# Cross attention of a Perceiver block: query heads side by side, maximum items around the sums, and passes written out

**Profiler page.** How to read it: one execution, slowest core, us unless ns; L and a number is a source line. 1 busy time by engine, 2 the same in 40 slices (tenths; PEclk the granted TensorE clock), 3 DMA queues, 4 the chain that set the end, 5 groups by cost and what they waited for, 6 DMA issues and landing times. The chain is left out here.

```text
span 1736.6 us, 28078 instructions
## 1 busy us (share of the span) xinstructions
PE 1512.9 (87%) x10425; PEld 727.2 (42%) x10425; DVE 1125.0 (65%) x2190; ACT 701.4 (40%) x839; POOL 522.1 (30%) x419
## 2 busy tenths in 40 slices
PE   4687875499999999999999999999999976889879
PEld 3345544233333333433433333333433343464747
DVE  7767785688657656666666566576575147667574
ACT  1444442044444444444444444444444410432334
POOL 5112223234524324224224234234231013313030
PEclk9898887599999999999999999999999998999899
DMA  6000000200000000000000000000000000000000
GB/s 119 1 1 1 0 1 20 64 11 11 10 21 11 10 21 11 10 21 11 11 20 11 20 11 11 21 11 10 23 10 1 11 7 6 1 1 13 7 0 13
DMA packets 36100, 24.81 MB, mean 14 GB/s; under 512 B 19208, under 2 KB 31120, under 8 KB 35984
## 3 DMA queue, kind: packets, MB, share of 16 engines
q1 hardware_dynamic: 34096, 23.09, 5.3%
q10 hardware_dynamic: 1888, 0.01, 0.1%
HBM read 21.65 MB, written 1.05 MB: 13 GB/s over the span
## 5 line engine op out<-in xcount | busy, mean ns | idle before, releaser
L1223 ACT ACTIVATE cross_expd<-banks 128x1024 f32<-128x1024 f32 x384 | 392.3, 1025 | 382.8 <-PE banks L1310 370.9
L1327 PE MATMUL banks<-cross_expd,keys 128*64 128x512 f32 (+1 forms) x1664 | 399.5, 604 | 5.3 <-PE banks L1259 4.0
L1310 PE MATMUL banks<-cross_q_hi,cross_ctx_T 64*128 64x512 f16 x1536 | 294.7, 380 | 12.8 <-issue 8.4
L1310 PE MATMUL banks<-cross_q_lo,cross_ctx_T 64*128 64x512 f16 x1536 | 292.9, 378 | 0.0
L1101 DVE TENSOR_REDUCE cross_part_max<-banks 128x1 f32<-128x512 f32 x256 | 175.4, 685 | 143.3 <-PE banks L1273 142.9
L882 POOL TENSOR_TENSOR keys<-keys,context_mean 128x832 f32<-128x832 f32 x32 | 51.7, 1616 | 543.0 <-DVE context_mean L910 543.0
L1102 DVE TENSOR_REDUCE cross_part_max<-banks 128x1 f32<-128x512 f32 x256 | 174.1, 680 | 0.0
L1327 PEld LDWEIGHTS banks<-cross_expd,keys 128*64 128x64 f32 (+1 forms) x1664 | 102.9, 136 | 165.0 <-issue 123.1
L1273 PE MATMUL banks<-cross_ctx_T,cross_q_hi 64*128 64x512 f16 (+1 forms) x1024 | 151.1, 333 | 14.9 <-DVE cross_part_max L1101 9.1
L1310 PEld LDWEIGHTS banks<-cross_q_hi,cross_ctx_T 64*128 64x128 f16 x1536 | 74.9, 94 | 184.8 <-issue 118.2
L1106 DVE TENSOR_REDUCE cross_part_max<-banks 128x2 f32<-128x512 f32 x128 | 87.6, 685 | 51.1 <-PE banks L1273 50.7
(11 more groups left out here) (246 smaller groups left out, 2195.0 us busy)
## 6 DMA issues: line engine op xcount, KB each, us to landing
keys<-in_ctx SPq DMA_DIRECT2D x32, 384.0 KB
prep_x<-in_x SPq DMA_DIRECT2D x4, 256.0 KB, 4.4
li_a<-in_L_xattn_a_li_w SPq DMA_DIRECT2D x4, 256.0 KB, 4.4
attended<-in_L_ffn_expert_w SPq DMA_DIRECT2D x1, 1024.0 KB, 8.0
cross_q_hi<-cross_max_rows SPq DMA_DIRECT2D x64, 2.0 KB
fin_x<-in_x SPq DMA_DIRECT2D x4, 256.0 KB, 3.0
out_x<-fin_acc SPq DMA_DIRECT2D x4, 256.0 KB, 2.3
keys<-in_ctx SPq DMA_DIRECT2D x32, 16.2 KB
```

Source lines behind the costliest of these rows:

```text
L1223: act.activation(expd[:, e:e + 2, 512 * (j % 2):512 * (j % 2) + 512], two, ACT.Exp, scale=SCORE_SCALE / QUERY_SCALE).then_inc(exp_done, 1)
L1310: last = nc.tensor.matmul(ps[:, SCORE + 2 * k + r, :], ctx_T[rows, slot_of(i), at:at + P], q[rows, slot_of(i), 512 * half:512 * half + 512 ...
L1327: last = nc.tensor.matmul(ps[CY * half:CY * half + CY, SUM, :], ctx_n[0:m, slot_of(i), j, :], expd[0:m, k, 512 * half:512 * half + 512], s ...
```

**Starting point.**

| what | value |
|---|---|
| the profiled execution's time | 1738.36 us |
| its span | 1736.6 us |
| PE busy, 1512.9 us | 87% |
| DVE busy, 1125.0 us | 65% |
| ACT busy, 701.4 us | 40% |
| POOL busy, 522.1 us | 30% |
| PE busy from 500 to 700 us, inside cross attention | 193.44 of 200 us |
| DVE busy there | 127.72 of 200 us |
| granted TensorE clock there | 1.00 |

**Task.**

```python
xn = _ln(x, lnx_g, lnx_b)              # [32, 64, 128]
yn = _ln(y, lny_g, lny_b)              # [32, 1601, 64]
q = jnp.einsum('bsc,hcd->bhsd', xn, wq)
k = jnp.einsum('btc,hcd->bhtd', yn, wk)
v = jnp.einsum('btc,hcd->bhtd', yn, wv)
a = jax.nn.softmax(jnp.einsum('bhsd,bhtd->bhst', q, k) * D ** (-0.5), axis=-1)
o = jnp.einsum('bhst,bhtd->bhsd', a, v)
```

**Patch.** The query item becomes "both": two items of a pair instead of four, each with heads of both halves of the partitions side by side in one bank. ScalarE and VectorE write its high and low parts to a small buffer, and eight DMAs for each pair copy them to both halves of the queries. The twelve maximum items of an item stand before and behind the sums, the two rest items in steps 3 and 7, "both" in steps 1 and 5, the rows in step 12 next to the turns. Mean and variance come at steps 2 and 6, between the early and the late item. The loops over passes are written out on every engine.

```diff
         first = turn + query + score[:6] + rest[:1] + [("turn2", 0), ("turn2", 1)] + rest[1:] + score[6:] + rows
...
             if ahead1:
-                for j, (m, late) in enumerate(((1, 0), (1, 0), (1, 1), (1, 0), (2, 0), (1, 0), (1, 0), (1, 0), (1, 0), (1, 0), (2, 0))):
-                    n = sum(len(t) for t in before + behind)
-                    before[j] += score[n:n + m]
-                    behind[j] += score[n + m:n + m + late]
-                before[11] += rows
+                at = iter(score)
+                for j in (0, 1, 2, 4, 6, 8, 10) if i % 2 else (0, 2, 4, 6, 8, 9, 10):
+                    before[j].append(next(at))
+                    if j in (2, 4, 6, 8, 10):
+                        behind[j].append(next(at))
+                before[3] += rest[:1]
+                before[7] += rest[1:]
+                before[12] += rows
             if ahead2:
                 if i % 2 == 0:
-                    behind[10] += turn + query[:1]
-                    before[12] += query[1:3]
-                    behind[12] += query[3:]
-                else:
-                    before[12] += turn
+                    before[1].append(both[0])
+                    before[5].append(both[1])
+                before[12] += turn
...
+                def place_queries(n, slot):
+
+                    sp.wait_ge(queries_ready, n + 1)
+                    for new, q in ((new_hi, q_hi), (new_lo, q_lo)):
+                        for r in range(2):
+                            for u in range(2):
+                                sp.dma_start(q[CY * u:CY * u + CY, slot:slot + 2, 512 * r:512 * r + 512], new[CY * r:CY * r + CY, :, :]).then_inc(queries_in, 16)
...
-                with sp.Fori(0, PASSES - 1) as g:
+                for g in range(0, PASSES - 1):
...
+                    elif kind == "both":
+
+                        dve.wait_ge(hi_done, ring.queries + 1)
+                        ring.queries += 1
+                        last = nc.vector.tensor_tensor(part_of(new_lo, item[1]), bank.rearrange("p (b n) -> p b n", b=2),
+                                                       part_of(new_hi, item[1]), ALU.subtract)
...
-                            if ahead2 and j == 1:
+                            for item in early:
+                                handle(ring, item, x, i)
+                            if ahead2 and j == 2:
                                 context.means(dve, x + 2, slot_of(i + 2))
-                            if ahead2 and j == 4:
+                            if ahead2 and j == 6:
                                 context.variances(dve, x + 2)
+                            for item in late:
+                                handle(ring, item, x, i)
...
+                    elif kind == "both":
+                        for q in range(4):
+                            for r in range(2):
+                                last = nc.tensor.matmul(bank[CY * r:CY * r + CY, :].rearrange("p (b q s) -> p q b s", b=2, q=4)[:, q, :, :],
+                                                        w["query_fold"][:, 8 * r + 4 * item[1] + q, 0, :],
+                                                        w["xqT"][:, x * S:x * S + 2 * S].rearrange("p (b s) -> p b s", b=2), start=True, stop=True)
...
+                            if i % 2 == 1 and j == 0 and early:
+                                pe.wait_ge(queries_in, (g * (HB // 2) + (i + 1) // 2) * 128)
```

More of the change, by code:

```diff
@@ L848, in __init__ @@
         self.parts = cut(3 + HB, 1).bitcast(F16).rearrange("p (v c) -> p v c", c=CY)
+        behind = flat[:, size * (4 + HB):size * (4 + HB) + HS].bitcast(F16).rearrange("p (v b n) -> p v b n", v=2, b=2)
+        self.new_hi, self.new_lo = behind[:, 0, :, :], behind[:, 1, :, :]
         self.ones = sb("ones", [P, TJ])
@@ L937, in cross_attention @@
         max_rows = sb("max_rows", [H // 2, P], F16)
+        new_hi, new_lo = context.new_hi, context.new_lo
         expd = sb("expd", [P, HELD, HS])
@@ L940, in cross_attention @@
         ring_filled, ring_done, hi_done = sem("ring_filled"), sem("ring_done"), sem("hi_done")
+        queries_ready, queries_in = sem("queries_ready"), sem("queries_in")
         max_ready, rows_ready, rows_in = sem("max_ready"), sem("rows_ready"), sem("rows_in")
@@ L959, in cross_attention @@
         query = [("query", k) for k in range(4)]
+        both = [("both", k) for k in range(2)]
         score = []
         for q in range(2):
-            score += [("long", k) for k in range(4 * q, 4 * q + 4)] + [("short", 4 * q), ("short", 4 * q + 2), ("rest", q)]
+            score += [("long", k) for k in range(4 * q, 4 * q + 4)] + [("short", 4 * q), ("short", 4 * q + 2)]
+        rest = [("rest", q) for q in range(2)]
         slots = lambda item: 2 if item[0] in ("long", "short") else 1
         rows = [("rows",)]
-        first = turn + query + score[:6] + [("turn2", 0), ("turn2", 1)] + score[6:] + rows
+        first = turn + query + score[:6] + rest[:1] + [("turn2", 0), ("turn2", 1)] + rest[1:] + score[6:] + rows
         def schedule(i, last):
@@ L972, in schedule @@
             if ahead1:
-                for j, (m, late) in enumerate(((1, 0), (1, 0), (1, 1), (1, 0), (2, 0), (1, 0), (1, 0), (1, 0), (1, 0), (1, 0), (2, 0))):
-                    n = sum(len(t) for t in before + behind)
-                    before[j] += score[n:n + m]
-                    behind[j] += score[n + m:n + m + late]
-                assert sum(len(t) for t in before + behind) == len(score)
-                before[11] += rows
+                at = iter(score)
[6 more added lines that the diff above has]
+                before[12] += rows
             if ahead2:
                 if i % 2 == 0:
-                    behind[10] += turn + query[:1]
-                    before[12] += query[1:3]
-                    behind[12] += query[3:]
-                else:
-                    before[12] += turn
+                    before[1].append(both[0])
+                    before[5].append(both[1])
+                before[12] += turn
             return list(zip(before, behind))
         ITEMS = sum(slots(item) for i in range(HB) for step in schedule(i, False) for item in step[0] + step[1])
-        QUERIES, FIRST = 4 * (HB // 2), sum(slots(item) for item in first)
+        QUERIES, FIRST = HB, sum(slots(item) for item in first)
         PASSES = B // HB
@@ L1001, in take, with part_of @@
                 return n
+        def part_of(new, k):
+            return new[:, :, 256 * k:256 * k + 256]
         def slot_of(x):
@@ L1027, in one_pass @@
                             context.load(sp, g * HB + (i + 2), slot_of(i + 2))
+                            if i % 2 == 0:
+                                place_queries(g * (HB // 2) + i // 2, slot_of(i + 2))
                         if not (last and i == HB - 1):
                             place_max(g * HB + (i + 1), slot_of(i + 1))
-                with sp.Fori(0, PASSES - 1) as g:
+                for g in range(0, PASSES - 1):
                     one_pass(g, False)
@@ L1072, in _ @@
                 one_pass(0, False)
-                with pool.Fori(1, PASSES - 1) as g:
+                for g in range(1, PASSES - 1):
                     one_pass(g, False)
@@ L1117, in take @@
                         dve.sem_inc(rows_ready, 1)
+                    if kind == "both" and item[1] == 1:
+                        dve.wait_ge(ring_done, ring.base + (n + 1))
+                        dve.sem_inc(queries_ready, 1)
                 def maxima(ring, x):
@@ L1122, in maxima, with handle @@
                     nc.vector.tensor_reduce(neg_max[:, :], part_max[:, :, :], AX.X, ALU.max, negate=True).then_inc(max_ready, 1)
+                def handle(ring, item, x, i):
+                    ahead = 2 if item[0] in ("turn", "both") else 1
+                    if item[0] == "rows":
+                        maxima(ring, x + 1)
+                    take(ring, item, x + ahead, slot_of(i + ahead))
                 ring = Ring(0)
@@ L1180, in _ @@
                 one_pass(0, False)
-                with dve.Fori(1, PASSES - 1) as g:
+                for g in range(1, PASSES - 1):
                     one_pass(g, False)
@@ L1198, in high, with high_both @@
                     act.copy(v, ps[:, RING + n % 3, :].rearrange("p (h b s) -> p h b s", h=4, b=2)).then_inc(hi_done, 1)
+                def high_both(n, base, k, m):
+                    act.wait_ge(ring_filled, base + (n + 1))
+                    if m:
+                        act.wait_ge(queries_in, 128 * m)
+                    act.copy(part_of(new_hi, k), ps[:, RING + n % 3, :].rearrange("p (b n) -> p b n", b=2)).then_inc(hi_done, 1)
                 def sums_out(x):
@@ L1229, in one_pass @@
                                 n = ring.take(item)
-                                if item[0] == "query":
-                                    high(n, ring.base, item[1], slot_of(i + 2))
+                                if item[0] == "both":
```

(9 more changed lines are left out.)

**Predicted.** The prediction took TensorE's own time to bound cross attention. Savings of 33 (queries), 20 (maximum items) and 6 us (loop) made 59 us, less 4 us for new waits, giving 1683 us, range 1660 to 1714.

**After the run.** Run time went down by 3.9%.

The changed kernel takes 1669.55 us (median of four runs, 1666.18 to 1671.7) against 1737.34 us before: ratio 0.9608, 95% interval 0.9591 to 0.9626, 67.8 us saved. The forecast was 1683 us, with 1660 to 1714 as its range. The profiled execution took 1666.18 us (span 1664.4 us).

A forecast was written before the change was run, and what follows sets the result against it.

The forecast's parts named there:

- TensorE bounds the stretch, and its waits are short: In cross attention TensorE was taken as the bound, its waits short and the other engines half busy; no size of its own.
- Queries: Cross attention's query matmuls: two 64-column heads side by side in one pass, from 69.9 to about 37 us, 33 us saved.
- Maximum items: Waits for VectorE's reductions at L1273 (14.9 us) and L1277 (12.9 us): about 20 of 27.8 us should go.
- Loops: The 8.4 us of "issue" in front of the scores (L1310): about 6 us should go.
- stall for code: Straight-line code stalling on its fetching, part of the feared case of 1750 us; chance of slower 0.09.
- New waits: 4 us given back, mainly fearing the maximum rows' wait, since they come one score step later.
- the feared late rows: Maximum rows land late and turns wait for GpSimd, over 2 us in each of 32 items; with code stalls, 1750 us.

**Why the prediction was right, and which terms were too small.**

The main cause of the 67.8 us is that TensorE's matmuls in cross attention got rid of two things: half of their time for the queries, about 32 us, and about 30 us around the maximum items. The larger part of the 30 us, some 20, were waits for VectorE's maxima; some 10 us were the small rest items, which had run alone and now run beside the scores (the split is an estimate, worked out below). Loops written out gave about 12 us more. Each was taken alone: with the old queries back the changed kernel took 1713.92 us in place of 1669.55 (44 us, of which 12 are that kernel's own wait), with the maximum items back in their old steps 1699.95 us (30 us), and the kernel before with nothing but its loops written out took 1727.19 us in place of 1738.88 (12 us). They add up to 74 us, a little over the measured saving; that their effects overlap is likely, but not shown. The new steps of the rows, of the turns and of mean and variance were not run alone.

- **TensorE bounds the stretch, and its waits are short: right in the first half only.** Its busy time fell by 49 us and the span by 72 us, while GpSimd's stayed at 522 to 523 us and VectorE's fell by 9 us. But VectorE, which the forecast counted among the half busy engines (127.72 of 200 us, 64%), set TensorE's pace as well: see the maximum items.
- **Queries, forecast 33 us: right in size, only half right in mechanism.** TensorE's time on them went from 69.9 to 32.9 us plus a first pair that stayed wide. The forecast put all of it on two heads running at the same time. With the eight matmuls of an item issued for one half and then for the other, they took 47.6 us and the kernel 1685.91 us: 64-wide weights, in two groups for a pair in place of three, save 18 us of 65.5, and alternating the halves 15 us more. The Trainium skill (TensorEngine Tiling (Array Packing), Performance Considerations) names 2× column tiling where the free dimension of the LHS, the stationary side, is 64. This trace agrees, 65.5 to 32.9 us for the same 15 pairs, but only with neighbours of different halves.
- **Maximum items, forecast 20 us: too small; measured 30 us.** The forecast took the idle time of two rows (14.9 + 12.9 us) as all that could go, and that step failed twice. First, those rows show too little. A float16 matmul of 512 columns is shown with 0.38 us, but where nothing waits the next starts 0.22 us after it, so each wait looks some 0.17 us shorter than it is: one rest started 0.38 us late, and its row showed 0.21. Of the 27.8 us only 11 went (16.4 + 0.1 are left), and one of the two rows even rose, while an item without queries became 1.3 us shorter (29.74 to 28.41 us from its first score to the next item's). Second, the forecast put nothing on the rests' own matmuls: ahead of the sums they took 0.21 us alone, and beside a score they cost some 0.04 us, by estimate 10 us for 62 rests.
- **Where the waits come from.** TensorE waits at VectorE's pace: its reductions (0.68 us for each bank) free the three banks. With the old steps and reductions over half of the columns the kernel took 1642.5 us, 57 us less than with the full ones, although TensorE did the same work; the idle time of the two rows fell by only 22.8 us of that. So these rows show less than half of such waits, and the new steps removed only a part of them. That this part comes near the 20 us that were forecast is luck. The Trainium skill (Perfetto Trace Analysis, Identifying the Most-Contended Engine) says that the matmul busy share is not a good measure of how close a kernel is to its limit (its roofline), because pipelined matmuls look smaller in the trace. These traces agree that the share misleads: with the old steps TensorE showed 871.45 of 900 us busy, 97%, and still each item became 1.66 to 1.80 us shorter with the shorter reductions. But here the matmuls look longer than they are, 0.38 us shown against 0.22 from start to start.
- **Which part of the new places did it.** Moving the two small rest items alone, in the kernel before, saved 13 us (1725.96 us); the next long item then waited, 0.49 us from its predecessor's start instead of 0.22. The rest of the 30 us goes with the long and short items, which now stand before and behind the 1.9 us of sums. That VectorE catches up during the sums is the likely reason, argued and not run alone.
- **Loops, forecast 6 us: too small; measured 12 us.** The forecast counted only the 8.4 us of "issue". The loop also lengthened each turn of the context: behind it TensorE sat idle 0.28 to 0.39 us, and 0.15 us with the loops written out. There TensorE waits on a count that the loop kept in a register; the trace put the idle time down to the turn's matmuls. No stall for code was seen.
- **New waits, forecast 4 us, and the feared late rows: about 6 us and no danger.** The wait for the DMA of the maximum rows rose from 3.1 to 4.9 us in all, and the turn of these rows waited 6.2 us for VectorE in place of 1.7. The copies of the queries (120 DMAs of 128 KB, 2.4 us from issue to landing) and GpSimd's later start delayed nothing that the list of TensorE's waits shows. What was not foreseen is that the first three items gained nothing (103.6 us before, 104.4 after); VectorE has extra work there.

Together the forecast gave 55 us; the two terms that were too small, by 10 and 6 us, make up the difference to 67.8 us and a little more.

**What to carry to other kernels.**

Where one engine's buffers come free at another's pace, read a wait from start to start of the matmuls, not from the idle column, and test it by shortening the other engine's work: here an engine that was busy two thirds of the time held up one that showed 97%. Place such items around a long stretch of other work, and not next to each other: here that gave 30 us in all, and moving the two smallest alone saved 13 us and moved part of the wait to the next item. Two 64-wide matmuls of different halves must alternate in the order of issue to give the full gain (32.9 us against 47.6 here).

**What was not expected of the hardware.**

- Weights of 64 columns made a stream of 128-column float32 matmuls cheaper even where neighbours used the same half: 16 instructions in 1.52 us, against 1.88 us for 16 of 128-wide weights. TensorE's weight loads for the queries took 64.0 us in the kernel before (16 pairs), 40.3 us so, and 25.7 us in turn (15 pairs each).
- A small matmul on one half of the partitions hides beside the next matmul on the other half: the score's other half started 0.04 us after the rest, and the next pair of scores 0.26 us after it, where 0.22 us is the pace without a rest.
- Behind each turn of the context TensorE sat idle 0.28 to 0.39 us in the loop, where its waits go by counts in registers, and 0.15 us with the same program written out with constants.
